# A two-image transformer block on one core: image 0's convolution between image 1's dense steps, and image 1's first layer norm inside image 0's attention

## The chip, the cores and the metric

One Trainium2 chip, one core. The time is the device time of one execution, in microseconds (us); the kernel before has a median of 875.96 us over 3 runs (875.66 to 875.99). The engines are PE (TensorE, matmuls and transposes; PEld its weight loads), DVE (VectorE), ACT (ScalarE), POOL (GpSimd) and SP (SyncE, which here issues nearly all DMAs). Each engine runs its own instruction list in order; engines wait for each other on semaphores.

## The reference

Two images of 128 channels and 48 x 48 pixels go through four residual blocks; `_ln_c` and `_ln_t` both normalise over the 128 channels:

```python
x = x + _L0_conv_ref(_ln_c(x), ...)      # windowed attention, 8 heads, 8x8 windows, stride 4, out projection
t = _to_tokens(x)
t = t + _L0_ffn_ref(_ln_t(t), ...)       # 8 experts, top 2; computed densely for all tokens; returns tokens + sum
x = _from_tokens(t, x)
x = x + _L1_conv_ref(_ln_c(x), ...)      # conv1 1x1 to 32 channels, group norm, 9x9/9x1 convolutions, group norm, relu,
                                         # conv2 1x1 to 128, group norm, relu, + its input
t = _to_tokens(x)
t = t + _L1_ffn_ref(_ln_t(t), ...)       # 16 experts, top 2; tokens sorted by expert
```

Both L0's experts and L1's convolution add their own normalised input, so the kernel adds "normed" to the residual twice for each image.

## The kernel before

An image is 2304 tokens, 18 tiles of 128 tokens, in 6 groups (NG) of 3 tiles (TG). The residual (XT) and the normalised tokens (TN) lie token-major in SBUF, one buffer per image, as do `CM` and `QY` channel-major.

The order of the work is written out by hand in the list `order`: phases such as ("LNA", b) or ("D", first, last). Each engine has a table from phase name to function, and `run` walks the one list on every engine, so each engine does its part of the phases in that order. Nothing is planned automatically; a phase listed earlier stands in front of all later ones on each engine that takes part in it.

The phases, in the order in which they come:

- **LNA b**: layer norm of image b. DVE: `tile_stats` (bn_stats, 18), `layer_norm` (seven small operations, ln_var; after ACT's square root, a reciprocal and 18 tensor_scalar at L1010, one ln_done for each group). PE transposes a group (L226) into bank 0 or 1 by turns, ACT copies it out twice, to queries (L835) and padded keys (L836). Once both images are done, DVE copies the key edges (L1031, L1033). SP writes the normalised tokens to DRAM in window order (`windows_out`, L331, four DMAs), then duplicates right edges (`window_edges`, L338, four) and, after these land, bottom edges (L342, four), for image 0 and 1, before the first value load.
- **A n**: 48 attention steps (24 for each image) and 8 more to drain. A step computes six windows on each of two halves. PE: scores (L572) one step ahead, transposes of step n-3 (L583), `weigh` of step n-4 (L596), on odd steps the projection (L607, bank 1). DVE: bias and maximum (L1043, L1045), sums and reciprocal (L1049, L1053). POOL: norm of step n-2 (L494), shift (L485), queries two steps ahead (L476). ACT: exp (L844), copies (L855, L863, L868). SP: four value loads for each step (`values`, L358), up to four steps ahead of `weigh`, because there are four value buffers.
- **YA b**: attention's output is transposed and added to the residual, with statistics. **LR l b**: layer norm before routing; for l = 0 POOL also adds normed to the residual, all 2304 columns at once (L510). **RT**: transposes, copies to `CM` (L825), router logits (L642). **RC**: DVE chooses two of the experts, with an exp on ACT (L888). **RX**: combine weights to rows and through DRAM.
- **D first last**: dense expert steps n = 0 to 95, 48 for each image, and four more to drain. PE: hidden layer of step n (L664), output of step n-4 (L680; a bias matmul L678 every eight steps). ACT: gelu (L896). POOL: gating (L522). Every eighth step DVE adds the sum to the residual (`added`, L1140) and takes statistics.
- **XL b**: layer norm before the convolution, transposes to `QY`, POOL adds normed. **XC**: conv1 (L769), ACT copies, group norm (`gn` on DVE, L1239 to L1255; `group_stats` on PE, L757; a square root on ACT, L936), padding (L950). **XT b from to**: 54 taps (L786, each two matmul instructions in the trace). **XM**: group norm and relu in the middle. **XU**: conv2 (L801), copies (L966), group norm, ReLU over all columns in one activation (L969). **XZ**: transposes and residual add (L1277) with statistics, one group behind.
- **RS b**: PE prefix sums (L693, L694), DVE slots (L1156 to L1192), then POOL scatters the tokens to DRAM sorted by expert: 36 indirect DMAs (L534).
- **M b**: 52 tiles through the chosen experts (L719, L730), loops with register counts. **F b**: POOL gathers (L546, 36 indirect DMAs), DVE combines (L1230), SP stores.

Before, the order reads:

```python
order = ([("LNA", b) for b in range(NB)] + [("A", n) for n in range(NB * STEPS + 8)] +
         [("YA", 0), ("LR", 0, 0), ("RT", 0, 0), ("D", 0, 4), ("RC", 0, 0), ("RX", 0), ("YA", 1), ("LR", 0, 1),
          ("D", 4, 14), ("RT", 0, 1), ("D", 14, 24), ("RC", 0, 1), ("D", 24, 32), ("RX", 1), ("D", 32, DN + DLAG)] +
         [("XL", 0), ("XC", 0), ("XT", 0, 0, 1), ("XL", 1), ("XM", 0), ("XC", 1), ("XU", 0), ("XT", 1, 0, 1 / 6), ("XZ", 0),
          ("XT", 1, 1 / 6, 4 / 9), ("LR", 1, 0), ("RT", 1, 0), ("RC", 1, 0), ("XT", 1, 4 / 9, 1), ("XM", 1), ("RS", 0),
          ("XU", 1), ("XZ", 1), ("LR", 1, 1), ("RT", 1, 1), ("RC", 1, 1), ("RS", 1)] +
         [("M", b) for b in range(NB)] + [("F", b) for b in range(NB)])
```

SBUF is shared by name: conv buffers of image 1 lie over the dense layer's weights, those of image 0 do not. Image 0's convolution uses PSUM banks 6 and 7, the dense steps 2 to 5, the transposes 0 and 1.

## Time and profile before

| what | us |
|---|---|
| median of 3 runs | 875.96 |
| the profiled execution, its own time | 877.65 |
| its span, first to last instruction | 875.9 |
| PE busy | 581.2 (66%) |
| POOL busy | 383.6 (44%) |
| DVE busy | 366.7 (42%) |
| ACT busy | 313.7 (36%) |
| mean granted TensorE clock | 0.799 |

The span runs through these stages: layer norms to 39 us; attention to 171; dense layer to 373; convolution and routing to 573, where scatter 1 begins; experts and gathers to the end. Busy time is the sum of an engine's instructions; the shares are means over stages with different limits. The granted clock is given as a share of full speed: 1.00 is 2.4 GHz and 0.50 is 1.2 GHz. In a timeline a row merges neighbouring instructions of one form: start, length, then "xN", and in brackets the engine's idle time before it and what ended it. "remote" and "issue" name waits for which the profile shows no releasing instruction.

### The profile page before, as it was taken

To read this page: it belongs to the slowest core of one execution; us is meant where nothing else is said; L and a number is where in the kernel's file an instruction comes from. 1 tells how busy PE (TensorE), PEld (TensorE's weight loads), DVE (VectorE), ACT (ScalarE), POOL (GpSimd) and SP (SyncE) were. 2 spreads that over 40 slices of the span, in tenths; PEclk is the share of its full clock that TensorE was granted. 3 is DMA by queue.
4 is the path that set the end of the run, shared out by engine and by line. 5 is a ranking of instruction groups with operands and counts; after the bars stand their busy time and mean duration, and the time that the engine had idled before them with its cause. 6 is when DMAs were issued, how large, how long until landed. Compare 5 with 4: busy or idle time off the path is not lost.

```text
span 875.9 us, 15991 instructions
## 1 busy us (share of the span) xinstructions
PE 581.2 (66%) x5352; PEld 478.3 (55%) x5353; DVE 366.7 (42%) x1109; ACT 313.7 (36%) x746; POOL 383.6 (44%) x425
## 2 busy tenths in 40 slices
PE   1569999774799999959779422431599840799300
PEld 0357777562587777737457312331599830799300
DVE  5747777348205011161255742540255410455622
ACT  1648888621335333420312210200255410455200
POOL 5369999321636666622000275067200077000374
PEclk9969999857879999969779655565699965899755
DMA  7423333323213333930000012011133322222322
GB/s 289 112 63 90 91 90 90 112 120 119 104 66 123 144 143 120 280 95 0 1 0 1 14 53 66 0 51 52 42 97 96 86 65 53 74 86 82 112 81 60
DMA packets 81257, 74.97 MB, mean 86 GB/s; under 512 B 9068, under 2 KB 74820, under 8 KB 80684
## 3 DMA queue, kind: packets, MB, share of 16 engines
q1 hardware_dynamic: 76588, 64.72, 23.2%
q0 software_dynamic: 4608, 9.45, 3.7%
q8 instruction: 37, 0.61, 0.3%
q14 instruction: 24, 0.20, 0.1%
HBM read 50.92 MB, written 23.63 MB: 85 GB/s over the span
## 4 chain that ended last, share of the span: by engine, by line
PE 47%; POOL 15%; DVE 12%; another core or an unknown queue 11%; issue 8%; ACT 4%; DMA 2%; SPq 0%; POOLq 0%; DVEq 0%; ACTq 0%
PE bank L719 11%; PE bank L680 7%; PE bank L664 7%; PE bank L786 7%; PE bank L730 5%; POOL gathered_or_att L485 4%; POOL padded_or_w L476 4%; POOL gathered_or_att L546 4%; POOL gathered_or_att L494 3%; PE bank L226 3%; PE bank L642 2%; DVE ln_stats L991 2%; DVE normed L1010 2%; PE bank L710 1%
## 5 line engine op out<-in xcount | busy, mean ns | idle before, releaser
L546 POOL DMA_INDIRECT gathered_or_att<-sorted_y,slot x72 | 68.4, 949 | 179.6 <-DMA sorted_y<-padded_or_w 158.2
L534 POOL DMA_INDIRECT sorted_x<-normed,slot x72 | 69.5, 965 | 147.1 <-DVE slot L1178 125.8
L522 POOL TENSOR_TENSOR padded_or_w<-padded_or_w,gathered_or_att 128x384 f32<-128x384 f32 x96 | 95.6, 1000 | 75.9 <-ACT padded_or_w L896 51.8
L1207 DVE TENSOR_TENSOR att_or_moe<-att_or_moe,bank 128x256 f32<-128x256 f32 x104 | 43.8, 421 | 141.1 <-ACT att_or_moe L910 70.7
L680 PEld LDWEIGHTS bank<-moe_or_conv,padded_or_w 128*128 128x128 f32 x576 | 81.3, 199 | 35.3 <-issue 8.4
L719 PE MATMUL bank<-att_or_moe,chan_major 128*128 128x128 f32 x416 | 60.9, 294 | 49.3 <-DVE att_or_moe L1207 27.1
L896 ACT ACTIVATE padded_or_w<-bank,moe_b 128x384 f32<-128x384 f32 x96 | 55.5, 580 | 91.9 <-PE bank L664 91.8
L680 PE MATMUL bank<-moe_or_conv,padded_or_w 128*128 128x128 f32 x576 | 84.1, 285 | 5.7 <-POOL padded_or_w L522 5.7
L664 PE MATMUL bank<-chan_major,moe_or_conv 128*128 128x384 f32 x192 | 82.7, 517 | 1.4 <-ACT padded_or_w L896 1.4
L719 PEld LDWEIGHTS bank<-att_or_moe,chan_major 128*128 128x128 f32 x416 | 55.8, 209 | 50.5 <-issue 50.5
L910 ACT ACTIVATE att_or_moe<-bank 128x256 f32<-128x256 f32 x104 | 39.9, 383 | 117.9 <-PE bank L719 62.6
L730 PE MATMUL bank<-w,att_or_moe 128*128 x416 | 66.6, 285 | 13.5 <-issue 11.6
L226 PE MATMUL bank<-consts,normed 128*128 128x128 f32 x144 | 34.5, 379 | 60.0 <-DVE normed L1010 55.2
L719 PE MATMUL bank<-chan_major 128*128 128x128 f32 x416 | 56.9, 281 | 16.5 <-DVE att_or_moe L1207 16.2
L730 PEld LDWEIGHTS bank<-w,att_or_moe 128*128 128x128 f32 x416 | 57.2, 200 | 14.8 <-issue 14.7
L719 PEld LDWEIGHTS bank<-chan_major 128*128 128x128 f32 x416 | 52.3, 197 | 17.0 <-DVE att_or_moe L1207 16.5
L226 PEld LDWEIGHTS bank<-consts,normed 128*128 128x128 f32 x144 | 23.0, 200 | 67.6 <-DVE normed L1010 56.5
L1140 DVE TENSOR_TENSOR residual<-residual,bank 128x384 f32<-128x384 f32 x12 | 6.6, 553 | 120.8 <-PE bank L680 120.8
L1199 DVE COPY chan_major<-padded_or_w 128x512 f32 x104 | 44.0, 425 | 18.9 <-PE bank L719 15.1
L855 ACT ACTIVATE gathered_or_att<-bank 64x384 f32<-64x384 f32 x96 | 46.2, 482 | 12.9 <-PE bank L583 12.3
L572 PE MATMUL bank<-padded_or_w 64*64 64x64 f32 x1152 | 46.9, 232 | 5.6 <-issue 2.9
L572 PEld LDWEIGHTS bank<-padded_or_w 64*64 64x64 f32 x1152 | 40.7, 143 | 14.6 <-issue 14.6
(167 smaller groups left out, 1078.7 us busy)
## 6 DMA issues: line engine op xcount, KB each, us to landing
gathered_or_att<-combine SPq DMA_DIRECT2D x24, 768.0 KB, 4.1
padded_or_w<-windows SPq DMA_DIRECT2D x192, 48.0 KB, 1.9
sorted_x<-zeros SPq DMA_DIRECT2D x26, 256.0 KB, 3.5
padded_or_w<-sorted_x SPq DMA_DIRECT2D x26, 256.0 KB
sorted_y<-padded_or_w SPq DMA_DIRECT2D x26, 256.0 KB, 2.4
padded_or_w<-in_moe_w SPq DMA_DIRECT2D x1, 4096.0 KB, 12.1
residual<-in_x_tok SPq DMA_DIRECT2D x2, 1152.0 KB, 6.4
out<-residual SPq DMA_DIRECT2D x12, 192.0 KB
```

The lines of the kernel that those rows point to most:

```text
L226: ins = nc.tensor.transpose(banks[n % 2][:, k * P:(k + 1) * P], a, IDN)
L522: nc.gpsimd.tensor_tensor(HB[n % DRING], HB[n % DRING], GB_[k % 3][:, n % 4, :], ALU.mult).then_inc(S("gated"), 1)
L534: nc.gpsimd.indirect_dma_start(xs_dram[b], bass.IndirectOffsetOnAxis(ap=POS[b][:, k, t:t + 1], axis=0), TN[b][:, t, :], None).then_inc(S(f ...
L546: nc.gpsimd.indirect_dma_start(G[k][:, t, :], None, ys_dram[b], bass.IndirectOffsetOnAxis(ap=POS[b][:, k, t:t + 1], axis=0)).then_inc(S(f" ...
L572: ins = nc.tensor.matmul(banks[2 + hf][m, w * KEYS:(w + 1) * KEYS], QBD[n % 4][m, w, :], KG[b][m, row:row + 2, k0:k0 + 2 * Q], start=True, ...
L664: nc.tensor.matmul(banks[HBANK[n % 2]][:, 0:DG], W1E[:, e, :], CM[b][:, g * DG:(g + 1) * DG], start=True, stop=True).then_inc(S("h_full"), 1)
L680: ins = nc.tensor.matmul(acc[:, t * P:(t + 1) * P], HB[n % DRING][:, t * P:(t + 1) * P], W2E[:, e, :], start=False, stop=(e == EX[0] - 1 a ...
L719: ins = nc.tensor.matmul(banks[2 + r % 2][:, a * P:(a + 1) * P], W12S[r][:, a, :], XTS[r][:, :], start=True, stop=True)
L730: ins = nc.tensor.matmul(banks[6 + r % 2][:, 0:P], HID[r][:, a * P:(a + 1) * P], W3[:, ds(e, 1), a, :], start=(a == 0), stop=(a == 1))
L786: ins = nc.tensor.matmul(banks[TAP[b][hh]][:, 0:HALF], TOEP[:, n, :], HP[b][:, hh * NW // 2 + a:hh * NW // 2 + a + NW // 2, kx:kx + IMG], ...
L855: ins = nc.scalar.activation(PTS[hf][k, :, wl, :], banks[4 + hf][k, 0:W].rearrange("p (n m) -> p n m", m=P), ACT.Copy)
L896: nc.scalar.activation(HB[n % DRING], banks[HBANK[n % 2]][:, 0:DG], ACT.Gelu, bias=B1C[:, e:e + 1]).then_inc(S("gelu"), 1)
```

## The change

The phases are cut into pieces and interleaved:

- Image 1's layer norm (statistics, normalising, transposes, copies, edges) is taken out of the time before attention and placed at steps 1 to 17. Image 1's transposes all go to bank 0 there, as the projection uses bank 1. Its windows are written to DRAM by SP between the value loads of steps 19 and 20, its edges between those of 21 and 22.
- Image 1's routing in the dense layer is spread over steps 10 to 15, its choice is at 17 and 19.
- POOL's addition of normed is cut into six pieces for each image and layer and placed between gatings.
- Image 0's convolution up to the middle relu comes between dense steps 52 and 99: layer norm ahead of step 52, transposes at 58 to 63, conv1 at 65, group norm at 66 to 73, three taps at each of steps 75 to 92, middle group norm at 93 to 98.
- `gn` keeps its code on DVE; PE's sums, ACT's square root and the activation that uses the coefficients become phases of their own (GS, GQ, XCH or XMH). The ReLU after conv2 is cut into six pieces (XUH), `z3_ready` counts them. In the residual additions DVE takes statistics of the same group directly behind the addition.
- After the dense layer XU 0 follows the layer norm of image 1, and RS 0 stands ahead of image 1's middle group norm on every engine.

```diff
+        half = DN // 2
+        early = dict(every(1, 1, [*groups("ST", 1), ("LN", "LNA", 1), ("SQ", "LNA", 1)]) + every(10, 1, groups("LT", "LNA", 1)) + [(17, ("EDGE", 1))])
+        early_t = dict(every(11, 1, groups("LNA", 1)))
+        order = [("PRE",), *groups("ST", 0), *normed("LNA", 0), *groups("LNA", 0), ("EDGE", 0)]
+        for n in range(NB * STEPS + 8):
+            order += [("A", n), *[d[n] for d in (early, early_t) if n in d]]
+        order += [*groups("YA", 0), *routing(0, 0), *groups("AN", "LR", 0, 0)]
+        order += spread(0, 4, [])
+        order += [("RC", 0, 0), ("RE", 0, 0), ("RX", 0), *groups("YA", 1), ("LN", "LR", 0, 1), ("SQ", "LR", 0, 1), *groups("LT", "LR", 0, 1)]
+        order += spread(4, half + DLAG, [
+            *every(10, 1, groups("RT", 0, 1)), *every(12, 4, groups("AN", "LR", 0, 1)),
+            (17, ("RC", 0, 1)), (19, ("RE", 0, 1)), (33, ("RX", 1))])
+        order += normed("XL", 0)
+        order += spread(half + DLAG, DN + DLAG, [
+            *every(58, 1, groups("XG", 0)), *every(60, 3, groups("AN", "XL", 0)),
+            (65, ("XC", 0)), (66, ("XCE", 0), ("GN", "XC", 0)), (69, ("GS", "XC", 0)), (71, ("GQ", "XC", 0)), (73, ("XCH", 0)),
+            *every(75, 1, taps(0, 0, 54)), (93, ("GN", "XM", 0)), (95, ("GS", "XM", 0)), (97, ("GQ", "XM", 0)), (98, ("XMH", 0))])
+        order += [*normed("XL", 1), *[("XU", 0, n) for n in range(8)], ("GN", "XU", 0), ("GS", "XU", 0), ("GQ", "XU", 0),
+                  *groups("XUH", 0), *groups("XG", 1), ("XC", 1), ("XCE", 1), ("GN", "XC", 1), ("GS", "XC", 1), ("GQ", "XC", 1), ("XCH", 1),
+                  *taps(1, 0, 9), *groups("XZ", 0), *groups("AN", "XL", 1), *taps(1, 9, 24),
+                  *routing(1, 0), *taps(1, 24, 36), ("RC", 1, 0), ("RE", 1, 0), *taps(1, 36, 54), ("RS", 0),
+                  ("GN", "XM", 1), ("GS", "XM", 1), ("GQ", "XM", 1), ("XMH", 1), *[("XU", 1, n) for n in range(8)],
+                  ("GN", "XU", 1), ("GS", "XU", 1), ("GQ", "XU", 1), *groups("XUH", 1), *groups("XZ", 1),
+                  *routing(1, 1), ("RC", 1, 1), ("RE", 1, 1), ("RS", 1),
+                  *[("M", b) for b in range(NB)], *[("F", b) for b in range(NB)]]
...
-            for b in range(NB):
-                windows_out(b)
-            for b in range(NB):
-                window_edges(b)
+            windows_out(0)
+            window_edges(0)
             for n in range(NB * STEPS):
+                if n == STEPS - 4:
+                    windows_out(1)
+                if n == STEPS - 2:
+                    window_edges(1)
                 values(n)
...
+            def add_normed(*ph):
+
+                *ln, g = ph
+                b, tiles = ln[-1], slice(g * TG, (g + 1) * TG)
+                pool.wait_ge(S("ln_done"), lns.index(tuple(ln)) * NG + g + 1)
+                nc.gpsimd.tensor_tensor(XT[b][:, tiles, :], XT[b][:, tiles, :], TN[b][:, tiles, :], ALU.add).then_inc(S(f"normed_added{b}"), 1)
...
+            def conv_out(b, g):
+                norm = gn_coef("XU", b)
+                cols = slice(g * DG, (g + 1) * DG)
+                nc.scalar.activation(QY[b][:, cols], CM[b][:, cols], ACT.Relu, **norm).then_inc(S("z3_ready"), 1)
...
+            def add_group(m, b, g):
+
+                t_wait_full(dve, m)
+                xt = XT[b][:, g * TG:(g + 1) * TG, :]
+                t_read(tt(xt, xt, t_bank(m)[:, 0:TG * P].rearrange("p (t c) -> p t c", c=P), ALU.add), m)
                 t_wait_read(dve, m)
-                tile_stats(b, NG - 1)
+                tile_stats(b, g)
```

`spread(first, last, pieces)` lists the dense steps with the pieces behind the step they are marked for; `every(start, step, pieces)` places one piece at each `step`; `taps` cuts the taps into threes; `normed` is statistics (LN), square root (SQ) and six normalising groups (LT); `routing` is the same and six groups of RT; AN is POOL's addition.

## Rows read from the trace of the kernel before

**Rows 1.** Busy us (x instructions) of each engine by stretch, clock, DMA
```profile
core 0: us, PE busy (x) PEld busy (x) DVE busy (x) ACT busy (x) POOL busy (x), PEclk, DMA share, GB/s
100.00:110.00 10.00, 9.29 (x246) 7.76 (x241) 7.66 (x19) 8.63 (x21) 10.00 (x14) 1.00 0.34 96
...
300.00:320.00 20.00, 20.00 (x115) 14.72 (x114) 2.28 (x8) 8.12 (x14) 14.50 (x15) 1.00 0.33 119
...
524.00:542.00 18.00, 5.62 (x24) 4.78 (x24) 5.76 (x18) 0.98 (x2) 13.73 (x15) 0.50 0.15 51
```

**Rows 2.** Timeline of POOL in steady attention: start us, length us, engine, line
```profile
100.76 0.82 POOL L476 TENSOR_TENSOR padded_or_w<-qy,consts 128x384 f32<-128x384 f32 x1
101.55 0.82 POOL L494 TENSOR_TENSOR gathered_or_att<-gathered_or_att,prob_rsum 128x384 f32<-128x384 f32 x1
```

**Rows 3.** Timelines of PE and SP to the first weigh; last, all value loads
```profile
57.21 0.55 PE L596 MATMUL bank<-gathered_or_att,padded_or_w 128*32 128x64 f32 x12 [6.29 <-DMA padded_or_w<-windows]
...
23.82 13.72 SPq L331 DMA_DIRECT2D windows<-normed  x8
37.59 3.70 SPq L338 DMA_DIRECT2D windows<-windows  x4
42.71 3.29 SPq L342 DMA_DIRECT2D windows<-windows  x4
...
L358 SPq DMA_DIRECT2D padded_or_w<-windows x192: 303/429/1887, 53.8 to 162.8; - x192
```

**Rows 4.** Timelines of DVE, POOL and ACT: normalising, statistics, a table load
```profile
17.02 3.17 DVE L1010 TENSOR_SCALAR normed<-residual,ln_values 128x128 f32<-128x128 f32 x5
...
15.65 4.44 POOL L455 TENSOR_TENSOR toeplitz<-consts,conv_rows 128x288 f32<-128x288 f32 x7
...
376.70 4.71 DVE L1010 TENSOR_SCALAR normed<-residual,ln_values 128x128 f32<-128x128 f32 x18
...
213.71 0.19 DVE L998 TENSOR_TENSOR ln_values<-ln_stats 128x18 f32<-128x18 f32 x1
...
216.85 0.91 DVE L1004 TENSOR_SCALAR ln_values<-ln_values 128x18 f32<-128x18 f32 x1
...
218.03 1.28 ACT L896 ACT_TABLE_LOAD   x1
219.32 1.05 ACT L896 ACTIVATE padded_or_w<-bank,moe_b 128x384 f32<-128x384 f32 x2
```

**Rows 5.** Timelines of POOL and PE in the first dense steps
```profile
223.13 5.03 POOL L510 TENSOR_TENSOR residual<-residual,normed 128x2304 f32<-128x2304 f32 x1 [5.40 <-DVE normed L1010]
...
229.17 1.65 PE L680 MATMUL bank<-moe_or_conv,padded_or_w 128*128 128x128 f32 x6 [5.67 <-POOL padded_or_w L522]
...
239.54 0.82 PE L226 MATMUL bank<-consts,normed 128*128 128x128 f32 x6
...
247.81 1.63 PE L664 MATMUL bank<-chan_major,moe_or_conv 128*128 128x384 f32 x2
```

**Rows 6.** Busy us by stretch, columns as in rows 1: taps of image 0 alone
```profile
400.00:410.00 10.00, 10.00 (x43) 7.67 (x42) 0.00 (x0) 0.00 (x0) 2.23 (x2) 1.00 0.00 0
```

**Rows 7.** Timelines of PE, DVE, POOL and ACT from the last dense addition to scatter 1
```profile
373.25 0.56 DVE L1140 TENSOR_TENSOR residual<-residual,bank 128x384 f32<-128x384 f32 x1 [7.83 <-PE bank L680]
...
444.39 6.59 PE L786 MATMUL bank<-moe_or_conv,toeplitz 128*128 128x288 f32 x18
...
468.79 16.61 PE L786 MATMUL bank<-moe_or_conv,toeplitz 128*128 128x288 f32 x60
...
496.66 1.27 POOL L534 DMA_INDIRECT sorted_x<-normed,slot  x1 [94.44 <-DVE slot L1178]
...
518.83 0.56 DVE L1277 TENSOR_TENSOR residual<-residual,bank 128x384 f32<-128x384 f32 x1 [3.84 <-remote]
...
547.63 0.87 ACT L825 ACTIVATE chan_major<-bank 128x384 f32<-128x384 f32 x2 [12.19 <-remote]
...
573.50 1.05 POOL L534 DMA_INDIRECT sorted_x<-normed,slot  x1 [31.36 <-DVE slot L1178]
```

**Rows 8.** Timeline of DVE while scatter 0 runs: one of nine such rows
```profile
530.03 0.35 DVE L1010 TENSOR_SCALAR normed<-residual,ln_values 128x128 f32<-128x128 f32 x1 [1.05 <-issue]
```

More of the change, by code:

```diff
@@ new lines, in spread, with every, taps @@
+        def spread(first, last, pieces):
+            marks = {}
+            for n, *some in pieces:
+                marks.setdefault(n, []).extend(some)
+            assert all(first <= n < last for n in marks)
+            for n in range(first, last):
+                yield ("D", n)
+                yield from marks.get(n, ())
+        def every(start, step, pieces):
+            return [(start + int(k * step), piece) for k, piece in enumerate(pieces)]
+        def taps(b, first, last):
+            return [("XT", b, m, min(m + 3, last)) for m in range(first, last, 3)]
@@ L682, in ym @@
                     ins.then_inc(S("y_used"), 1)
-                for n in range(first, last):
-                    if n < DN:
-                        hid(n)
-                    if n >= DLAG:
-                        ym(n - DLAG)
+                if n < DN:
+                    hid(n)
+                if n >= DLAG:
+                    ym(n - DLAG)
             def route_b(b):
@@ L781, in taps @@
                         pe.wait_ge(S("y_read"), NB * NG)
-                count = 2 * KA * KX
-                for m in range(round(first * count), round(last * count)):
+                for m in range(first, last):
                     hh, n = divmod(m, KA * KX)
@@ L805, in conv_sum @@
-            def conv_sum(b):
-                pe.wait_ge(S("z3_ready"), b + 1)
-                for g in range(NG):
-                    pe_group(pe, group_base[("XZ", b)] + g, [QY[b][:, (g * TG + k) * P:(g * TG + k + 1) * P] for k in range(TG)])
-            run(LNA=lna, A=lambda n: attend(att, n), YA=attended, RT=route_a, RX=comb_rows, D=dense, RS=route_b, M=moe, XL=conv_norm, XC=conv1, XT=taps,
-                XM=lambda b: group_stats(G2, ("XM", b)), XU=conv2, XZ=conv_sum)
+                r, hh = divmod(n, 2)
@@ L888, in logit_exp, with dense @@
                 nc.scalar.activation(RT[:, 1, 0:TT * EX[l]], RT[:, 0, 0:TT * EX[l]], ACT.Exp).then_inc(S("logit_exp"), 1)
-            def dense(first, last):
-                for n in range(first, min(last, DN)):
+            def dense(n):
+                if n < DN:
                     act.wait_ge(S("h_full"), n + 1)
@@ L1126, in comb_rows, with dense @@
                 nc.vector.tensor_copy(CMS[0:n, P:2 * P], banks[XBANK][0:n, P:2 * P]).then_inc(S("comb_out"), 1)
-            def dense(first, last):
-                for n in range(max(first, DLAG), last):
-                    if (n - DLAG) % EX[0] == EX[0] - 1:
-                        added((n - DLAG) // EX[0])
+            def dense(n):
+                if n >= DLAG and (n - DLAG) % EX[0] == EX[0] - 1:
+                    added((n - DLAG) // EX[0])
             def added(gg):
```

329 lines of the change are left out of this document (151 added, 178 removed).

## The prediction

> **What bounds the kernel now.** I read the shares of the span by stretch first, since each stage has its own limit, then each stage's timeline, and last the waits. In attention [rows 1] POOL is busy 10.00 of 10 us, and its timeline [rows 2] shows one operation every 0.79 us; a step has three (shift, queries, norm): 2.36 us. DVE, ACT and PE have 2.3, 1.4 and 0.7 us in ten to spare. In the dense layer (second line of [rows 1]) PE is busy 20.00 of 20 us at granted clock 1.00 (2.4 GHz), with 115 matmuls; eight steps hold 66, so a step is 1.45 us. Behind it, with scatter 0 running, PE has 5.62 of 18 us at 0.50 (1.2 GHz) and no engine is full: there the chain of waits decides. So the sum is made stage by stage, in four parts, against the profiled execution's 877.65 us (span 875.9, 1.7 above the median of 875.96).
>
> **Part 1, before and in attention.** What starts steady attention is the first value tile: PE's `weigh` stands until 57.21, 6.29 us, for a DMA of the windows [rows 3]. SP's queue explains it: both images' windows go out, then right and bottom edges of each, and values only at 53.8. With image 0 alone: rows issued from 23.82, four issues and a landing (6.4 us, estimated from the 3.7 us of four issues and the wait behind them), right edges 3.7 and 1.4 of waiting, bottom 3.3: values at 38.7, landed 3.4 later, at 42.1. The scores start at 28 instead of 39.2, since image 0's edges need not wait for image 1, and reach the first `weigh` 12 us on, so they don't bind. Gain 15.
>
> Against it, image 1's layer norm now runs beside a full POOL. What DVE work costs there is in [rows 4]: five normalising operations take 3.17 us while POOL's 0.63 us operations run back to back, one per POOL operation; with POOL idle 18 take 4.71 us. Of the seven small statistics operations one takes 0.19 and the last 0.91 us. With POOL at 0.79 us, three normalisings cost 2.4 us, and DVE with 1.85 us of its own per step is late by 1.9: 11 us over six steps; were they free of POOL, ACT's two copies of 0.57 us would still cost 0.8 a step, 5 us. I take 11, as POOL is as full here as in the row. From the first of the seven to the end of the last it is 4.05, 3.5 late after DVE's slack of 0.5. The square root needs two table loads of 1.28 us [rows 4] on ACT, 2.5 late. Edges and bn_stats add 1.5; 2.5 of all this overlaps. Cost 16 (9 to 19). The Trainium skill (GPSIMD Engine Reference, Specifications) says the same of the two engines: they share the SBUF interface where DVE uses both ports or two SBUF inputs. The load itself agrees with the skill (ScalarE: Activation LUTs, What ACT_TABLE_LOAD costs) but its 1.38 us drain does not show: the next activation starts 0.01 us after the load. By its 2.66 us a switch the six added switches would add some 8 us of ACT time; I go by the row.
>
> SP: image 1's windows move between value loads. An issue of values takes 0.57 us ([rows 3]: 192 between 53.8 and 162.8), 2.27 a step, so SP has little slack, but the slow steps let it reach its full lead of four steps. From `weigh(16)` done to the landing of values(22): 2.7 (rows), 4.5 (two steps), 3.7 + 1.4 + 3.3 (edges), 2.3, 1.9 = 19.8 against 13.7 to the time of need: 5 to 6 late, taken as 5. With no lead it is 10, with overlap 2. PE waits in front of it, and so does everything. **Part 1: -15 + 16 + 5 = +6** (-6 to +14).
>
> **Part 2, dense steps of image 0.** Before, POOL adds 2304 columns in one operation of 5.03 us [rows 5] ahead of the gating of step 4, and PE stands 5.67 us, then runs at half clock to 233 (1.9 lost: six matmuls there take 1.65 us against 0.83). In pieces of 384 columns, later and between gatings, that goes: POOL's step is 1.0 us of PE's 1.45, and a piece 0.84 (a sixth of 5.03). The routing of image 1 in a lump takes 8.3 us (from 239.54 to 247.81) and leaves PE at half clock to 253; spread, it is 6 x 1.0, and the clock should hold: 2.2 + 2.5. Sum 12; contention of the normalising with gatings, which it didn't meet before, may cost 2. **-10** (-13 to -4).
>
> **Part 3, dense steps of image 1.** The steps have no PE idle time, so PE work moved in costs its length: taps, 108 matmuls at 43 per 10 us [rows 6], 25.1; 18 transposes as in the routing, 2.5; conv1, 1.2. **+28.8.** Around it stalls. The square root at step 52 waits for the last addition of step 51: about 3.2 us, then 0.2, a load 1.28, a gelu 0.58 make 5.4, where PE has two steps (3.1): 2.3. The normalising beside POOL's gating goes one per 1.3 us (1.31 is the shortest pitch), 18 in 24 us, while the transposes of steps 58 to 63 want the last after 17: nominally 7, but a standing PE empties POOL and frees DVE, so 3. The group norm's operations are slowed likewise: 2.7. **+8** (3 to 14), nothing for hidden POOL work.
>
> **Part 4, after the dense layer.** Before: last addition 373.25, scatter 0 from 496.66 [rows 7]: 123.4 us. New, from the end T of the dense layer: XU 0 is paced by ACT (8 in 7.2, as before) from T+3.3; group norm 6.2, ReLU and copies of XG 1 7 us, conv1 3, group norm 4 and padding 1.1: taps from T+33. The first 9 taps take 6.6, XZ 0 additions 7, statistics and first normalising 3; PE meanwhile runs 15 taps and comes to the routing at T+51: 6.5; 30 taps 16.6: T+74 (durations of the same work in the timeline of before, the taps' in [rows 7]); prefix 1.1 and slots 7: scatter 0 at T+82.5, 41 earlier. 36 scatters at 1.26 end at T+128. From there to scatter 1 it was 31.3: the chain of image 1 was starved, DVE 3.84 us and ACT 12.19 us for something remote (the row says nothing more; both came while POOL issued scatters), ending 5 us behind the last issue. Now slots 0 stand in front of GN XM 1 on DVE (11 us longer on that chain), so 1 more is taken: scatter 1 at T+160 against T+200.3 [rows 7]. **-40** (-57 to -27). POOL, SP and PE after scatter 1 keep their order, so its length is kept.
>
> **Sum:** 877.65 + 6 - 10 + 28.8 + 8 - 40 = 870.5, less 1.7: 869 as a median.
>
> **Rivals.**
> - *The starving doesn't catch image 1* (0.15). It needs the remote waits to fall elsewhere. The bare chain reaches scatter 1 at T+143: 17 less, 852. For it: before, DVE ran 17 us of the scatter undisturbed. Against: two engines were caught once each. The Trainium skill (Runtime: NRT & Kernel Launch, Instruction fetch mechanics) holds that crossing an instruction block is mostly hidden; if these waits are fetches, the rows speak against it.
> - *Attention hides the layer norm* (0.12): only ACT's copies count, 11 less, 858. The busy shares speak for it, [rows 4] against.
> - *Slower: scatter 0 starves the whole tail* (0.20). More of image 1 now lies behind its start: 92 DVE operations to the end of normalising, against 78. In [rows 8] a normalising comes every 1.40 us. At that pace 32 are done in 45.5 us, and GN XU 1, XZ 1 and the norm (21 us, plus 5) follow the last scatter: scatter 1 at T+173, 13 more: 882. It decides slower from T+167 on, that is when over 39 us lie between the scatters.
> - *The costs cancel the gain* (0.10): part 1 at +11 and part 3 stalls at 11: 876.
> - The forecast as summed, 862 to 875: 0.43.
>
> **Numbers.** Under 0.2% (1.75 us) this kernel's measurement can't tell from no change. Forecast and the two faster rivals make faster 0.66 (a little of the forecast lies above 874); same 0.08; slower 0.26, from the slow rival and the tail of the costs. The range is 850 to 886: it takes in 852 and 882; signs differ, and the likeliest case alone is 862 to 875.
>
> **What would show it.** First `weigh` near 42, last near 173; normalising of image 1 at 0.8 us each; a PE wait for windows near step 22. No PE wait of 5 us at step 8 of the dense layer. PE busy through the steps with taps, waits of 1 to 3 us at square roots and first transposes. Scatter 0 82 us behind the dense layer's last addition, scatter 1 78 us later. Wrong if attention ends before 160, if PE stands over 15 us in the taps' steps, or if scatters lie closer than 62 or farther than 90.

## The result and the profile after

The changed kernel takes 881.47 us as a median of 12 runs (876.26 to 883.52), against 875.97 of the kernel before beside it: ratio 1.0058, 95% interval 1.0041 to 1.0076. It is 5.5 us (0.6%) **slower**, small but clear of the noise; forecast were 869 us, a gain. The measured time lies inside the stated range, 850 to 886, but the change goes the other way. The profiled execution took 884.15 us (span 882.4), the one of before 877.65.

The timeline of the changed kernel in attention (columns here and below: start us, duration us, engine, line, operation, what it writes and reads, count, and in brackets the idle time before it and what ended it):

```profile
42.75 0.54 PE L637 MATMUL bank<-gathered_or_att,padded_or_w 128*32 128x64 f32 x24 [1.04 <-DMA padded_or_w<-windows]
...
61.24 1.85 DVE L1053 TENSOR_SCALAR normed<-residual,ln_values 128x128 f32<-128x128 f32 x3
...
114.11 0.87 PE L637 MATMUL bank<-gathered_or_att,padded_or_w 128*32 128x64 f32 x24 [7.15 <-DMA padded_or_w<-windows]
...
176.75 0.33 ACT L900 ACTIVATE qy<-bank 128x192 f32<-128x192 f32 x1 [1.80 <-PE bank L648]
```

and the end of attention in the kernel before:

```profile
170.30 0.33 ACT L868 ACTIVATE qy<-bank 128x192 f32<-128x192 f32 x1 [1.80 <-PE bank L607]
```

The first `weigh` comes at 42.75 instead of 57.21 [rows 3]; three normalisings take 1.85 us, one per POOL operation, where they take 0.79 with POOL idle [rows 4: 18 in 4.71]; and PE waits 7.15 us for image 1's windows. Attention ends, with ACT's last copy of its output (`y_out` below), at 176.75, 6.45 us behind before's 170.30.

The same view in the dense layer and at its end:

```profile
271.10 1.61 PE L723 MATMUL bank<-moe_b,att_or_moe 24*128 24x384 f32 x2 [3.97 <-DVE residual L1180]
...
313.36 0.91 PE L709 MATMUL bank<-chan_major,moe_or_conv 128*128 128x384 f32 x2 [1.43 <-ACT padded_or_w L923]
...
346.27 0.91 PE L709 MATMUL bank<-chan_major,moe_or_conv 128*128 128x384 f32 x2 [0.78 <-ACT padded_or_w L923]
...
407.95 0.56 DVE L1180 TENSOR_TENSOR residual<-residual,bank 128x384 f32<-128x384 f32 x1 [0.51 <-PE bank L725]
```

The 5.67 us wait of [rows 5] is gone. A new one of 3.97 us stands at 271: the addition that PE waits for is queued on DVE behind the routing choice of image 1, and the clock drops behind it. The two waits at square roots, 1.43 and 0.78, are all that PE has in the steps with the convolution: 2.2 us against the 8 forecast. Behind the first transposes there is none. The last dense addition is at 407.95, before at 373.25 [rows 7].

Behind the dense layer, POOL's scatters and what DVE does beside them:

```profile
493.38 1.27 POOL L580 DMA_INDIRECT sorted_x<-normed,slot  x1 [72.81 <-DVE slot L1218]
494.95 0.97 POOL L580 DMA_INDIRECT sorted_x<-normed,slot  x1 [0.30 <-issue]
...
515.90 0.56 DVE L1107 TENSOR_TENSOR residual<-residual,bank 128x384 f32<-128x384 f32 x1 [1.80 <-issue]
...
519.70 0.55 DVE L1107 TENSOR_TENSOR residual<-residual,bank 128x384 f32<-128x384 f32 x1 [2.53 <-remote]
...
520.40 0.88 PE L278 MATMUL bank<-consts,qy 128*128 128x128 f32 x3 [2.93 <-issue]
...
527.40 0.55 DVE L1107 TENSOR_TENSOR residual<-residual,bank 128x384 f32<-128x384 f32 x1 [6.43 <-issue]
...
535.80 0.56 DVE L1107 TENSOR_TENSOR residual<-residual,bank 128x384 f32<-128x384 f32 x1 [7.13 <-remote]
...
544.20 0.55 DVE L1107 TENSOR_TENSOR residual<-residual,bank 128x384 f32<-128x384 f32 x1 [7.13 <-remote]
...
579.76 1.04 POOL L580 DMA_INDIRECT sorted_x<-normed,slot  x1 [40.91 <-DVE slot L1218]
```

The addition at 535.80 reads transposes that PE finished at 521.3 (520.40 + 0.88), and its engine had been idle since 528.7. It waits for no data that the trace shows. One group comes per 8.4 us. The last scatter is issued by 538.9; the last stall ends at 544.20, and from there the work runs at its usual pace:

```profile
548.36 4.71 DVE L1053 TENSOR_SCALAR normed<-residual,ln_values 128x128 f32<-128x128 f32 x18
```

Nor does the stalling begin with the scatters. The group norms from 494 to 515, which pass from DVE to PE, back and to ACT, run without a stall; the first stall sets in 24 us behind the first scatter (16 in scatter_mid below, 18 in the kernel before). Scatter 1 starts 171.8 us behind the last dense addition (forecast 160, before 200.3), 86.4 behind scatter 0 (forecast 77.5, before 76.8).

**The stages of every run** (profiled executions; from the starts of the named instructions; dense end is the last dense addition). Each ratio is to runs of the kernel before made beside that kernel, whose medians were 874.8 to 878.1, so kernels are best compared by their ratios:

| kernel | last `y_out` | dense end behind it | scatter 0 behind that | scatter 1 behind scatter 0 | median us, ratio to before with its interval |
|---|---|---|---|---|---|
| before | 170.3 | 203.0 | 123.4 | 76.8 | 875.97 |
| changed | 176.8 | 231.2 | 85.4 | 86.4 | 881.47, 1.0058 [1.0041, 1.0076] |
| att_undone | 169.2 | 228.0 | 88.4 | 86.2 | 877.04, 1.0025 [1.0006, 1.0043] |
| conv_behind | 173.1 | 196.0 | 140.9 | 85.6 | 900.43, 1.0282 [1.0252, 1.0311] |
| conv_behind2 | 171.0 | 197.0 | 130.7 | 76.6 | 880.68, 1.0056 [1.0036, 1.0076] |
| one_scatter | 172.5 | 228.6 | 85.4 | 62.7 | 857.27, 0.9777 [0.9739, 0.9814] |
| scatter_late | 172.3 | 229.4 | 129.8 | 46.6 | 887.10, 1.0139 [1.0099, 1.0178] |
| scatter_split | 170.9 | 228.8 | 88.2 | 70.5 | 868.56, 0.9913 [0.9894, 0.9932] |
| scatter_mid | 173.0 | 228.7 | 88.2 | 76.9 | 873.20, 0.9966 [0.9944, 0.9988] |
| choose_19 | 173.4 | 224.0 | 88.8 | 85.8 | 875.88, 0.9985 [0.9965, 1.0005] |
| conv1_first | 173.6 | 226.3 | 79.8 | 85.6 | 870.43, 0.9935 [0.9911, 0.9960] |
| ln_front | 167.3 | 226.0 | 88.1 | 86.2 | 872.61, 0.9965 [0.9938, 0.9992] |
| paced | 171.4 | 228.1 | 85.4 | 86.3 | 839.51, 0.9571 [0.9544, 0.9599] |
| tiny_all | 175.6 | 229.3 | 88.3 | 77.9 | 867.95, 0.9903 [0.9866, 0.9940] |
| paced_all | 172.0 | 229.8 | 84.5 | 67.0 | 774.94, 0.8867 [0.8834, 0.8900] |
| before_paced | 171.7 | 201.6 | 121.9 | 67.6 | 784.74, 0.8963 [0.8934, 0.8992] |
| combo_paced | 166.2 | 223.8 | 78.5 | 67.0 | 759.48, 0.8670 [0.8640, 0.8699] |
| combo_half | 166.0 | 225.5 | 79.7 | 63.6 | 755.80, 0.8618 [0.8577, 0.8659] |

Runs with the same attention code end it between 170.9 and 176.8; the profile of the changed kernel is at the upper end. With the same dense layer (from changed to paced_all, without the two conv_behind and choose_19) it takes 226.0 to 231.2, in the middle 228.7. From scatter 1 to the end it is 301 to 307 us in every kernel without pauses, 297 in tiny_all, 263 in paced and 219 to 221 with the full or half pauses.

### The profile page after: what moved, and what is told of

It reads as the page before. It is cut to its first block, busy times and chain, and to the rows that moved or that the text cites. A ratio compares the mean times of both kernels' runs of the same rounds, so it can differ in the third digit from the quotient of the medians.

```text
span 882.4 us, 16046 instructions
## 1 busy us (share of the span) xinstructions
PE 579.8 (66%) x5352; PEld 477.8 (54%) x5353; DVE 398.2 (45%) x1109; ACT 321.5 (36%) x762; POOL 387.8 (44%) x445
## 4 chain that ended last, share of the span: by engine, by line
PE 47%; DVE 13%; another core or an unknown queue 11%; issue 8%; ACT 7%; POOL 6%; SPq 3%; DMA 3%; POOLq 0%; DVEq 0%; ACTq 0%
PE bank L763 10%; PE bank L725 7%; PE bank L709 7%; PE bank L824 7%; PE bank L774 5%; POOL gathered_or_att L592 4%; PE bank L681 2%; PE bank L278 2%; DVE normed L1053 2%; PE bank L648 2%; DVE ln_stats L1027 2%; ACT gathered_or_att L887 2%; SPq L404 2%; PE bank L754 1%
## 5 line engine op out<-in xcount | busy, mean ns | idle before, releaser
L568 POOL TENSOR_TENSOR padded_or_w<-padded_or_w,gathered_or_att 128x384 f32<-128x384 f32 x96 | 95.6, 1003 | 103.1 <-ACT padded_or_w L923 76.9
L1053 DVE TENSOR_SCALAR normed<-residual,ln_values 128x128 f32<-128x128 f32 x144 | 63.8, 520 | 0.3
L278 PE MATMUL bank<-consts,normed 128*128 128x128 f32 x144 | 32.3, 355 | 42.5 <-DVE normed L1053 36.6
L533 POOL TENSOR_TENSOR gathered_or_att<-gathered_or_att,score_max 128x384 f32<-128x384 f32 x48 | 39.8, 830 | 24.6 <-DVE score_max L1087 24.5
```

The costliest lines, as they stand in the source:

```text
L568: nc.gpsimd.tensor_tensor(HB[n % DRING], HB[n % DRING], GB_[k % 3][:, n % 4, :], ALU.mult).then_inc(S("gated"), 1)
L1053: ins = ts(TN[b][:, t, :], XT[b][:, t, :], LNV[:, 0, t:t + 1], LNV[:, 5, t:t + 1], ALU.subtract, ALU.mult)
```

## The experiments

**First question: which part costs, and is it the scatters?** att_undone puts image 1's layer norm and windows back:

```diff
-order = [("PRE",), *groups("ST", 0), *normed("LNA", 0), *groups("LNA", 0), ("EDGE", 0)]
+order = [..., *groups("LNA", 0), *groups("ST", 1), *normed("LNA", 1), *groups("LNA", 1), ("EDGE", 0), ("EDGE", 1)]
```

> Part 1 of the change undone: the layer norm of image 1 and its windows stand in front of attention again, the rest is the changed kernel. Theory: the 6.4 us by which attention ends later (176.75 against 170.30) are paid one for one, so the time falls by 6 to 7, to about 875, and the first weigh is back at 57. Rival: the dense layer and what follows give the time back anyway; then it stays within 2 of 881.5.

877.04 us, less of a gain than expected. By the ratios, attention's part is 0.33% of before, 2.9 us (give or take 2.2, estimated from the two intervals); the profiled 6.45 belongs to that one execution. The rest of the change alone is 2.2 us (0.5 to 3.8) slower than before, and that is where the forecast had a gain of 13.2 (-10 + 28.8 + 8 - 40).

one_scatter issues 2 of image 0's 36 scatters and leaves out the others:

```diff
-                for t in range(TT):
+                for t in range(TT if b else 1):
```

> The changed kernel with 2 of image 0's 36 scatters; it leaves out 34, so image 0's second expert layer works on zeros. Theory (the scatters hold up the other engines' remote waits): the additions of the last convolution of image 1 come at about 1.2 us each instead of 8.4, the waits of 6.4 and 7.1 us on DVE and of 6.8 and 7.5 us on PE are gone, and scatter 1 starts 25 to 28 us earlier, near 553; the kernel takes about 855. Rival (the chain on DVE is simply longer, with the slots of image 0 in front of the group norm): scatter 1 stays within 5 us of 580 and the time within 5 of 881.

Scatter 1 came at 549.2, 62.7 us behind scatter 0, and the additions 1.17 us apart, with no wait:

```profile
510.19 0.54 DVE L1107 TENSOR_TENSOR residual<-residual,bank 128x384 f32<-128x384 f32 x1
...
511.36 0.54 DVE L1107 TENSOR_TENSOR residual<-residual,bank 128x384 f32<-128x384 f32 x1
...
549.23 1.05 POOL L580 DMA_INDIRECT sorted_x<-normed,slot  x1 [60.14 <-DVE slot L1218]
```

So the 34 scatters cost 23.7 us (86.4 - 62.7) of the distance: shown, not argued.

scatter_late moves slots and scatters of image 0 behind image 1's routing:

```diff
-*taps(1, 36, 54), ("RS", 0),
-*routing(1, 1), ("RC", 1, 1)
+*taps(1, 36, 54),
+*routing(1, 1), ("RS", 0), ("RC", 1, 1)
```

> Slots and scatters of image 0 moved behind the routing transposes of image 1, so that the convolution of image 1 has no scatters beside it. Theory: group norm, additions and layer norm of image 1 run without waits of over 3 us, the first transposes of the routing come near 520, scatter 0 starts at 535 to 540 and its 36 end at 580 to 586; choice and slots of image 1 (27 us of work) then stand in the scatters' shadow and are held up, scatter 1 at 590 to 600, time 891 to 901. Rival (scatters hold up nothing): scatter 1 follows scatter 0 at once, at 581 to 586, time 883 to 888, and the additions are no faster than 8 us apart.

Between the two expectations: 887.1 us. The additions ran 1.17 us apart. The choice and the slots of image 1, 48 small operations on DVE with an exp on ACT and prefix sums on PE between them, ran unhindered beside the first 25 us of scatters, so scatter 1 followed at once. Then the expert layer stood:

```profile
543.28 0.46 DVE L1146 TENSOR_TENSOR route<-route 128x288 f32<-128x288 f32 x1
...
590.18 1.13 PE L763 MATMUL bank<-chan_major 128*128 128x128 f32 x8 [2.81 <-DVE att_or_moe L1247]
...
612.99 0.38 ACT L937 ACTIVATE att_or_moe<-bank 128x256 f32<-128x256 f32 x1 [20.02 <-remote]
613.41 0.42 DVE L1247 TENSOR_TENSOR att_or_moe<-att_or_moe,bank 128x256 f32<-128x256 f32 x1 [23.04 <-issue]
```

ACT's activation at 612.99 reads a bank that PE had filled by 591.3. It is not DVE alone that is held.

scatter_split lets POOL issue 16, wait for image 1's routing matmuls (24 us without an issue), and issue 20:

```diff
+                    if b == 0 and t == 8:
+                        pool.wait_ge(S("logits"), 4)
```

> The changed kernel; POOL issues 16 of image 0's 36 scatters, waits until the routing matmuls of image 1 are done, and issues the other 20. Theory (scatters hold up the work beside them only while they are being issued, and choice and slots not at all, as the run with late scatters showed: chosen 11.8 us after the first scatter with no wait): the additions of image 1 come 1.2 us apart again, scatter 1 follows the last scatter 0 at 560 to 564 instead of 579.8, and the time is 863 to 867. Rival: whatever scatters are left over cost the same later; scatter 1 stays at 578 to 582, time 880 to 883.

868.56 us (863 to 867 expected), scatter 1 at 558.4 (560 to 564 expected), 70.5 us behind scatter 0. The additions, all in the break between the two lots, come 1.17 us apart. This alone beats both kernels.

**Second question: does moving the convolution pay?** conv_behind puts it back behind the dense layer.

```diff
-            *every(58, 1, groups("XG", 0)), ..., *every(75, 1, taps(0, 0, 54)), ...])
+order += spread(half + DLAG, DN + DLAG, [])
+order += [*normed("XL", 0), *groups("XG", 0), ..., *taps(0, 0, 54), *normed("XL", 1), ..., *[("XU", 0, n) for n in range(8)],
```

> Convolution of image 0 behind the dense layer again, with the rest of the change kept (attention, additions and routing in pieces). By the sum on record this loses 40 and gains 36.8, so it is 3 slower, 884 to 885. By the trace of the changed kernel moving it cost about 36.8 in the dense layer and gave back 28.4, so undoing it gains 8: 873 to 875, last dense addition near 371, scatter 0 near 493, scatter 1 near 570. A third theory: nothing moves, 881, because the scatters starve whatever runs beside them.

900.4 us, which no theory had: the edit left image 1's first convolution behind the second one of image 0, so that image 1's taps began 86 us behind the dense layer (71 before), which settles nothing but shows what this order is worth. conv_behind2 has the order of before there:

```diff
+                  ..., *taps(0, 0, 54), *normed("XL", 1), *groups("XG", 1), ("GN", "XM", 0), ..., ("XC", 1), ..., ("XU", 0, ...),
-*taps(1, 36, 54), ("RS", 0), ("GN", "XM", 1), ("GS", "XM", 1), ("GQ", "XM", 1), ("XMH", 1),
+*taps(1, 36, 54), ("GN", "XM", 1), ("GS", "XM", 1), ("GQ", "XM", 1), ("XMH", 1), ("RS", 0),
```

> Convolution of image 0 behind the dense layer in exactly the order of the kernel before (first convolution of image 1 and its group norm ahead of the second one of image 0, slots behind the middle group norm), with the change's attention, additions and routing in pieces kept. Theory: the 900 of the first try came from the order behind the dense layer, where taps of image 1 began 86 us behind the last dense addition against 71 before; with the order restored scatter 0 starts 120 to 125 us behind it, scatter 1 another 77, and the time is 875 + 4.4 for attention - 8 for the dense layer: 870 to 874, so moving the convolution costs 8 to 11. By the sum on record undoing it is a loss of 3: 884 to 885.

880.68 us: neither my 870 to 874 nor 884. The dense layer takes 197.0 instead of 203.0, so spreading routing and additions gained 6, but the tail takes 207.3 instead of 200.3: with additions in pieces POOL works beside each normalising (18 take 8.10 us at 371.47 here, and as long at 411.40 in the changed kernel; before 4.71 [rows 4]). What that costs here was not tried by itself. Moving the convolution, from this kernel to the changed one, costs 31.6 in the dense layer (228.6 - 197.0) and gives back 33 to 35.5. Of this nothing can be measured in the time: the ratios are 1.0056 and 1.0058.

**Third question: how much is the order, how much the stall?** scatter_mid puts slots and scatters of image 0 behind the middle group norm, as before:

```diff
-*taps(1, 36, 54), ("RS", 0), ("GN", "XM", 1), ("GS", "XM", 1), ("GQ", "XM", 1), ("XMH", 1),
+*taps(1, 36, 54), ("GN", "XM", 1), ("GS", "XM", 1), ("GQ", "XM", 1), ("XMH", 1), ("RS", 0),
```

> The changed kernel with slots and scatters of image 0 behind the middle group norm of image 1, as before the change, instead of ahead of it. Theory (the stalls decide, and the order of the two matters little): scatter 0 starts 4 to 6 us later (90 to 93 behind the last dense addition), the chain of image 1 is 11 us further when it starts, and scatter 1 comes 77 to 80 us behind it, at 168 to 172: time 876 to 881. Rival (the longer chain on DVE is the 9 us): scatter 1 at 161 to 163, time 870 to 872.

My theory falls, and the rival is nearer than it: 873.2 us, scatter 1 at 165.0 behind the dense layer, 76.9 behind scatter 0, just before's distance.

```profile
489.86 1.27 POOL L580 DMA_INDIRECT sorted_x<-normed,slot  x1 [75.58 <-DVE slot L1218]
...
504.56 0.54 DVE L1107 TENSOR_TENSOR residual<-residual,bank 128x384 f32<-128x384 f32 x1
509.15 0.56 DVE L1107 TENSOR_TENSOR residual<-residual,bank 128x384 f32<-128x384 f32 x1 [3.34 <-remote]
515.48 0.55 DVE L1107 TENSOR_TENSOR residual<-residual,bank 128x384 f32<-128x384 f32 x1 [5.06 <-remote]
518.47 2.40 DVE L1053 TENSOR_SCALAR normed<-residual,ln_values 128x128 f32<-128x128 f32 x9
521.76 0.35 DVE L1053 TENSOR_SCALAR normed<-residual,ln_values 128x128 f32<-128x128 f32 x1 [0.89 <-issue]
...
566.71 1.05 POOL L580 DMA_INDIRECT sorted_x<-normed,slot  x1 [31.29 <-DVE slot L1218]
```

Additions start 11.2 us behind the first scatter, not 22.5, and normalising is done when the last scatters are issued, though from 521 on it comes one per 1.40 us. Without stalls this order would have 62.7 - 11 = 52 us between the scatters (estimated), so the stall costs 25 here (by that estimate) and 24 in the changed kernel. The scatters take the same from either order; the 11 us by which slots 0 lengthen the chain come on top, nearly whole.

choose_19 starts the routing choice of image 1 behind the addition at step 19, not ahead of it:

```diff
-            (17, ("RC", 0, 1)), (19, ("RE", 0, 1)), (33, ("RX", 1))])
+            (19, ("RC", 0, 1)), (21, ("RE", 0, 1)), (34, ("RX", 1))])
```

> The changed kernel with the routing choice of image 1 behind the dense layer's second addition (step 19 instead of 17), so that eight more steps pass before the next addition has to be done. Theory: the wait of 4 us at 271 and the half clock behind it go, the last dense addition comes 4 to 6 us earlier after the end of attention (223 to 225 us behind the last y_out instead of 228 to 231), time 876 to 878. Rival: the choice ends too late for the comb rows at step 34 and PE waits there as long: 881 to 883.

875.88 us, dense end 224.0 behind `y_out`, 5 less than the middle 228.7, as expected. Busy time and granted clock (PEclk) by stretch, of the changed kernel and then of this one:

```profile
262.00:272.00 10.00, 6.03 (x33) 4.22 (x32) 9.73 (x17) 2.81 (x5) 8.32 (x9) 0.91 0.43 157
272.00:282.00 10.00, 10.00 (x47) 7.59 (x46) 0.58 (x3) 2.64 (x5) 3.96 (x5) 0.74 0.01 2
```

```profile
262.00:272.00 10.00, 10.00 (x59) 7.45 (x58) 6.77 (x13) 4.06 (x7) 8.82 (x10) 1.00 0.25 95
272.00:282.00 10.00, 10.00 (x60) 7.43 (x60) 1.62 (x6) 4.00 (x7) 7.21 (x8) 1.00 0.47 172
```

The columns are busy us (and instructions) of PE, weight loads, DVE, ACT and POOL, clock, DMA share and GB/s. PE's idle 4 us are gone, and the clock stays at 2.4 GHz.

conv1_first moves image 1's first convolution ahead of image 0's last group norm:

```diff
-*[("XU", 0, n) for n in range(8)], ("GN", "XU", 0), ..., *groups("XUH", 0), *groups("XG", 1), ("XC", 1), ("XCE", 1), ("GN", "XC", 1)
+*[("XU", 0, n) for n in range(8)], *groups("XG", 1), ("XC", 1), ("XCE", 1), ("GN", "XU", 0), ..., *groups("XUH", 0), ("GN", "XC", 1)
```

> The changed kernel, with transposes, copies and first convolution of image 1 ahead of the group norm of image 0's second convolution. Theory: taps of image 1 start at 24 to 27 us behind the last dense addition instead of 33.9, scatter 0 at 77 to 80 instead of 85.4 to 88, scatter 1 follows 86 us later all the same: 7 to 9 us less, 872 to 874. Rival: image 0's chain (copies of ReLU, additions, routing) is what scatter 0 waits for, and it is not moved: scatter 0 stays at 85 to 88 and the time at 880 to 882.

870.43 us: taps of image 1 at 24.5 behind the dense layer, scatter 0 at 79.8, as the theory had it, and 2 us more gained than expected.

ln_front keeps the layer norm in front, but writes image 1's windows between the first value loads:

```diff
-                if n == STEPS - 4:
+                if n == 2:
                     windows_out(1)
-                if n == STEPS - 2:
+                if n == 4:
                     window_edges(1)
```

> Layer norm of image 1 in front of attention as before the change, but its windows are written between the first value loads (rows ahead of the third, edges ahead of the fifth), so that the first value tile waits for image 0's windows alone. Theory: scores start at 37.4 as with part 1 undone, the first weigh at 49 to 51 instead of 57.4 (the scores' pipeline needs 12 us), no wait for windows near step 22, last y_out at 162 to 164 instead of 169.2, and the time is 6 less than with part 1 undone: 870 to 872. Rival: SP falls behind with four more issues and two landings among the first value loads, PE waits 3 to 5 us at the fifth or sixth value tile, and the gain is 0 to 2: 875 to 877.

872.61 us, between the two. The first `weigh` came at 49.9, but SP fell behind as the rival said: values for the fifth tile were issued only behind the bottom edges, and attention ended at 167.3 instead of 162 to 164.

```profile
49.41 3.17 SPq L383 DMA_DIRECT2D windows<-windows  x4
54.76 4.06 SPq L387 DMA_DIRECT2D windows<-windows  x4
58.87 16.36 SPq L403 DMA_DIRECT2D padded_or_w<-windows  x29
```

```profile
62.31 0.87 PE L636 MATMUL bank<-gathered_or_att,padded_or_w 128*32 128x64 f32 x24 [3.51 <-DMA padded_or_w<-windows]
```

**Fourth question: what about the scatters holds the others?** paced puts a memset on POOL behind each scatter of image 1 (the expectation says 1152 columns; they are 576, 0.59 us):

```diff
+                        if b:
+                            nc.gpsimd.memset(HC[0][:, :, :], 0.0).then_inc(S("pace"), 1)
+                            pool.wait_ge(S("pace"), 2 * t + k + 1)
```

> The changed kernel with a memset of 1152 columns (about 1.1 us by the 0.75 us of the 784 columns of the padding) behind each of image 1's 36 scatters, so that one comes each 2.4 to 2.6 us and all take about 90 us instead of 45. Theory A (the expert layer of image 0 stands as long as scatters come, whatever their pace): the stall from scatter 1's start to its end doubles, the time rises by about 45, to 926. Theory B (they stand because the scatters come back to back): the loop goes on in the gaps; it has 75 us of work, so it is done at about the same time as the scatters, 20 to 40 us sooner than in the changed kernel, and the time falls to 840 to 860.

839.5 us, theory B. More POOL work and slower scatters, and 42 us less, 40 of them behind the start of scatter 1. The next three pause behind all scatters and image 0's gathers, before_paced in the kernel before; tiny_all has `[:, 0:1, 0:1]`, one column, in the place of `[:, :, :]`, and combo_half further down `[:, 0:1, 0:288]`:

```diff
+                nc.gpsimd.memset(HC[0][:, :, :], 0.0).then_inc(S("pause"), 1)
+                pool.wait_ge(S("pause"), pauses[0])
```

> The changed kernel with the memset of 576 columns (0.59 us) behind every scatter of both images and every gather of image 0; image 1's gathers, with which nothing runs, stay as they are. Theory (only indirect transfers issued back to back hold up the others): the last convolution and routing of image 1 run unhindered and are ready at 148 us behind the last dense addition, but the 36 paced scatters of image 0 take 70 us and end at 155 to 157, where scatter 1 starts (171.7 before); the expert layer of image 1 no longer stands for 40 us beside the gathers. 839.5 - 15 - 40 = 785, in 778 to 800. Rival (only the scatters of image 1 matter, or gathers hold up otherwise): 822 to 840.

> The kernel before, with the same pauses behind every scatter and the gathers of image 0. It is to be set against the changed kernel with the pauses. Theory (the starving took what the sum gave to the earlier scatter 0): without it the change is worth what the sum said for it, less its overestimates: the changed kernel with pauses is 5 to 15 us faster than this one; this one takes 790 to 802. Rival (the change gains nothing anyway, its cost in the dense layer eats it): both are within 2 us, or this one is faster.

> As the changed kernel with all pauses, but the memset has one column, so that a pause is a wait for a tiny operation: a scatter each 1.5 to 1.6 us instead of 1.94. Theory A (what frees the others is that POOL waits for its own operation between two transfers, however short): no stalls, scatter 1 at 148 to 150 behind the last dense addition, 6 us less than with the long pause or the same. Theory B (a gap of about 0.9 us is needed for each, by time): the stalls are back in part, and it takes over 800.

774.9, 784.7 and 868.0 us: the first two are faster than expected, and 9.8 us apart; tiny_all bears out its theory B. It waits for POOL's own operation between two transfers as the others do, so that wait alone frees nobody. POOL's timeline in paced_all:

```profile
499.44 0.97 POOL L587 DMA_INDIRECT sorted_x<-normed,slot  x1 [0.28 <-POOL conv_mid L579]
500.41 0.59 POOL L579 MEMSET conv_mid<- 128x576 f32 x1
501.28 0.97 POOL L587 DMA_INDIRECT sorted_x<-normed,slot  x1 [0.28 <-POOL conv_mid L579]
```

in tiny_all:

```profile
500.26 0.96 POOL L587 DMA_INDIRECT sorted_x<-normed,slot  x1 [0.28 <-POOL conv_mid L579]
501.23 0.11 POOL L579 MEMSET conv_mid<- 128x1 f32 x1
501.62 0.96 POOL L587 DMA_INDIRECT sorted_x<-normed,slot  x1 [0.28 <-POOL conv_mid L579]
```

and in combo_half:

```profile
479.52 0.97 POOL L586 DMA_INDIRECT sorted_x<-normed,slot  x1 [0.28 <-POOL conv_mid L578]
480.49 0.35 POOL L578 MEMSET conv_mid<- 128x288 f32 x1
481.12 0.97 POOL L586 DMA_INDIRECT sorted_x<-normed,slot  x1 [0.28 <-POOL conv_mid L578]
```

Between transfers lie 0.30 us in the changed kernel, 0.39 in tiny_all, 0.63 in combo_half and 0.87 in paced_all. Stalls stay in the first two (smaller in tiny_all beside the convolution, where two additions wait 2.3 us each) and are gone in paced_all; combo_half has single ones of 2 to 4.5 us left. The expert layer beside scatters, in stretches of tiny_all and of paced_all:

```profile
600.00:620.00 20.00, 6.96 (x26) 5.64 (x26) 1.55 (x4) 1.76 (x6) 15.83 (x31) 0.50 0.14 49
```

```profile
580.00:600.00 20.00, 20.00 (x182) 20.00 (x181) 14.53 (x29) 11.48 (x43) 16.94 (x22) 1.00 0.50 141
```

26 matmuls against 182, with POOL busier in the second (16.94 of 20). From the first to the last scatter of image 1 PE does 57 matmuls in 44 us in the changed kernel, 122 in 48 in tiny_all, 477 in 60 in combo_half and 562 in 68 in paced_all.

And the change itself is worth 9.8 us (774.9 against 784.7; the intervals of the ratios, 0.8834 to 0.8900 and 0.8934 to 0.8992, don't meet) once nothing stalls: POOL then sets the distance of the scatters in both, 67 us, and the earlier scatter 0 passes through whole (121.9 - 84.5 = 37.4, less 28.2 in the dense layer). The profiled execution of paced_all is 110.5 us shorter than the changed kernel's: 84 of them lie behind the start of scatter 1, 19 between scatter 0 and scatter 1.

combo_paced joins ln_front, conv1_first, choose_19 and the pauses; combo_half has the shorter pause.

> Everything found together: layer norm in front with windows between the first value loads, first convolution of image 1 early, choice at step 19, pauses of 576 columns behind scatters and the first gathers. If the parts add up: 775 for the changed kernel with pauses, less 8 for attention, 8 to 11 for the early convolution and 3 to 5 for the choice: 751 to 757. Rival (in the paced kernel POOL's 70 us of scatter 0 are the bound, and something else is ready early for nothing): 757 to 766.

> As the kernel with everything together, with pauses of 288 columns (0.3 to 0.4 us) instead of 576, a transfer each 1.6 to 1.7 us. Theory A (any pause of over 0.6 us between two transfers is enough): no stalls, scatter 0 takes 59 us instead of 70, scatter 1 starts 6 to 8 us earlier, time 744 to 752. Theory B (the share of time in which POOL issues has to be below about a half): stalls of several us are back, 765 to 850.

759.5 and 755.8 us. The parts do not quite add up (751 to 757 was expected for the first; the rival's 757 to 766 was met). Against paced_all the profiled stages give 5.8 us for attention instead of 8, 6.0 for the convolution instead of 8 to 11, and 6.0 in the dense layer where 3 to 5 stood for the choice. combo_half has the lowest median of this study, 14% below before; the shorter pause brought less than theory A said, and its interval overlaps combo_paced's.

## Why the prediction was wrong

- **Part 1 (+6): mechanism right, somewhat too big.** First `weigh`, the lock step of normalising and POOL, and the wait for windows at step 22 came as written (7.15 us where 5 stood). Cost 2.9 us by the ratios, give or take 2.2.
- **Part 2 (-10): right in sign, 6 by conv_behind2.** The choice, now beside full steps, made a wait of 3.97 us of its own, which the sum lacked; choose_19 removes it, and with it 5 us.
- **Part 3 (+28.8 + 8): 31.6.** PE work was costed rightly; the stalls around it, 8, were 2.2 in the trace, which leaves 29.4 for the work, 28.8 forecast. (The terms of its first stall add up to 5.3, not 5.4.) Parts 2 and 3 together: 26.8 forecast, 25.7 measured (the middle 228.7 of all runs, less 203.0), and 28.2 in the profiled execution.
- **Part 4 (-40): this step failed.** "11 us longer on that chain, so 1 more is taken": scatter_mid shows that the 11 us cost 9.5 (86.4 against 76.9), as the stall is about 24 us in either order and absorbs nothing. The estimate of 24 rests on one_scatter and, for scatter_mid, on the sum beside it. Scatter 0 itself came 3 to 6 us late (its terms for the taps add up to T+31.8, not T+33; 33.9 measured). Part 4 measured 26 to 28.5 where 40 stood; part 1 was 3 too high and parts 2 and 3 within 1.4, so this is about the whole error of 12.5.
- **The slower rival (0.20)** had the outcome right, 882 us and over 39 us from the last scatter 0 to scatter 1 (41 measured), but not the way to it. In the changed kernel no normalising ran at 1.40 us: the 18 came behind the scatters, in 4.71 us, and it was the additions that were held, one per 8.4 us. The trace of before, with DVE and ACT each caught during scatter 0, bore more than 0.20.
- Its own signs of being wrong did not warn: attention did not end before 160, and the scatters lie 86.4 us apart, inside 62 to 90, though 9 more than forecast.
- I took the stalls as a given of the length. They are caused, by transfers that follow each other 0.30 us apart, and with them the change loses; without them (paced_all against before_paced) it gains 9.8 us, about what the sum said. That match is in part luck: in that pair attention costs 0.3 us where 6 stood. Nor were the stalls the only way back: scatter_mid and conv1_first beat before with the stalls in place.

## What to carry to other kernels

When an engine is idle with its inputs ready while POOL issues indirect transfers back to back, put a pause of POOL work between them before moving anything else: here 0.59 us of it alone was worth 10% of the kernel before and 12% of the changed one, where the move of a whole convolution was worth nothing. A pause of 0.35 us did about as well in the joined kernel, the only one where it was tried; 0.11 us brought 1.5%. When work is put ahead of a chain that runs in such a shadow, count its full length; here the stall did not hide it. And a long block of small operations must start right behind the last thing of its queue that others need, not right ahead of it.

## What the hardware showed that I had not expected

Indirect transfers with 0.30 to 0.39 us between them held PE, ACT and DVE up for as much as 20 us at a time; with 0.87 us they held nobody up, and with 0.63 hardly. A longer pause also means fewer transfers per us (one each 1.26, 1.36, 1.60 and 1.84 us), and no run separates the two. It did not set in at once: beside scatter 0 nobody was held for the first 16 to 25 us. Within that time choice, slots and group norms ran at full pace, across three engines; later the additions, the transposes and ACT's copies stood, and in scatter_mid and the kernel before DVE's normalising slowed from 0.26 to 1.40 us. It outlasts them too. SP's load, which waits until all 36 have landed, is issued at 540.13 in the changed kernel, and the last stall ends 4.1 us later; in scatter_mid and the kernel before it is 4.1 and 4.2. DMA bandwidth is not it, and no load of instructions shows beside the stalls: in 490 to 520 and 520 to 546 us of the changed kernel (queue, kind, packets, MB, share of the 16 DMA engines)

```profile
q0 software_dynamic: 640, 1.31, 12.7%
q14 instruction: 1, 0.01, 0.1%
```

```profile
q0 software_dynamic: 512, 1.05, 11.8%
q1 hardware_dynamic: 1056, 0.52, 6.8%
q8 instruction: 1, 0.02, 0.3%
```

there are two instruction packets in all for four stalls. paced_all has as many in 490 to 520 without a stall, and scatter_late has none in 592 to 612, where ACT stands. These views show only two instruction queues, so this speaks against instruction loading and does not exclude it. The Trainium skill (SBUF — State Buffer, SBUF: two separate sides) has an exclusive lock on the pair of ports that DVE and POOL share, held for a whole instruction, while PE and ACT have ports of their own. That would fit the slow normalising; ACT's 20.02 us it does not explain. What resource the transfers hold stays open, and so does whether the pause works by its length or by what POOL does in it: apart from the one long break of scatter_split, no kernel had a gap without an operation.
